# Symmetric matrices of a cross-attention kernel: their transposes go from TensorE to the transfer queue

## The edit

The banks are no longer copied whole. ScalarE reads the small columns of sums into `ms` and rounds the 128 x 128 matrices, times 2 S_M, to a 16-bit high part `ah`, now after the normalising and the high half of the rows of tile L+4 (before, for a batch that ends within a tile, ahead of them). VectorE reads the same banks for the low rest `al`, behind the statistics of step L+2, and halves it. The queue of transfers transposes `ah` and `al` into `ahT` and `alT`; GpSimd and VectorE combine them into the low part of the symmetric matrix. The products use `ah` and that low part. The eight TensorE transposes a batch, the symmetric addition, and the splitting of its result are gone. The first product into a bank now also waits for VectorE's read (`k_al`). In the query stage the reciprocal of the ratio and its product come later in the order.

```diff
@@ transfers
+                def key_matrix_turn(b):
+                    sp.wait_ge(k_ah, len(MM) * b + len(MM))
+                    wait(sp, k_u, 2 * b)
+                    sp.dma_start_transpose(out=ahT..., in_=ah[:, b % 2]...).then_inc(k_aht, 16)
+                    sp.wait_ge(k_alh, b + 1)
+                    sp.dma_start_transpose(out=alT..., in_=al).then_inc(k_alt, 16)
...
@@ GpSimd
-                def key_m_low(b, g):
...
+                def key_turned_less_high(b, g):
+                    pool.wait_ge(k_aht, 16 * b + 16)
+                    nc.gpsimd.tensor_tensor(half_of(ahT, g), half_of(ahT, g), half_of(ah[:, b % 2]..., g), ALU.subtract).then_inc(k_d1, 1)
+                def key_lows(b, g):
+                    pool.wait_ge(k_alt, 16 * b + 16)
+                    nc.gpsimd.tensor_tensor(half_of(alT, g), half_of(alT, g), half_of(al, g), ALU.add).then_inc(k_d2, 1)
...
@@ TensorE
                     if first:
                         wait(pe, k_mev, b)
+                        wait(pe, k_al, len(MM) * b)
...
-                def key_turn_m(b, g):
...
-                    for n in range(HH):
-                        last = nc.tensor.transpose(UU[:, n * D:n * D + D], msb[:, g * HH + n, 2:RC], ident[:, :])
...
                 def key_apply(b, g):
-                    pe.wait_ge(k_ml, 2 * b + g + 1)
+                    pe.wait_ge(k_sl, 2 * b + g + 1)
...
@@ ScalarE
                 def key_m_out(b):
...
+                    for g, bank in enumerate(MM):
+                        hs = heads_of(g)
+                        high = bank[:, 0:(hs.stop - hs.start) * MC]...[:, :, 2:RC]
+                        nc.scalar.activation(ah[:, b % 2, hs, :], high, ACT.Copy, scale=S_A).then_inc(k_ah, 1)
+                def key_sums_out(b):
...
+                        nc.scalar.activation(ms[:, hs, 0:2], sums[:, :, 0:2], ACT.Copy, scale=S_M)
+                        last = nc.scalar.activation(ms[:, hs, 2:6], sums[:, :, RC:MC], ACT.Copy, scale=S_M)
                     last.then_inc(k_mev, 1)
-                def key_m_high(b, g):
...
                     if T - 2 in straddles:
                         key_tail_rows(T - 2)
-                        key_m_out(pieces[T - 2][0][0])
                     if there(T + 2):
                         key_normalise(T + 2)
                         key_high(T + 2)
+                    for b in ended(T - 2):
+                        key_sums_out(b)
+                        key_m_out(b)
...
@@ VectorE
-                def key_symmetric(b, g):
...
+                def key_m_low(b, g):
+                    if g == 0:
+                        wait(dve, k_d2, 2 * b)
+                    dve.wait_ge(k_ah, len(MM) * b + g + 1)
...
+                    nc.vector.scalar_tensor_tensor(out=al..., in0=bank..., scalar=S_A, in1=ah[:, b % 2, hs, :],
+                                                   op0=ALU.mult, op1=ALU.subtract).then_inc(k_al, 1)
+                def key_half_low(b):
+                    dve.wait_ge(k_al, len(MM) * b + len(MM))
+                    nc.vector.tensor_scalar(al, al, 0.5, None, ALU.mult).then_inc(k_alh, 1)
+                def key_symmetric_low(b, g):
+                    dve.wait_ge(k_d1, 2 * b + g + 1)
+                    dve.wait_ge(k_d2, 2 * b + g + 1)
+                    nc.vector.scalar_tensor_tensor(out=half_of(ahT, g), in0=half_of(ahT, g), scalar=0.5, in1=half_of(alT, g), ...).then_inc(k_sl, 1)
...
                     for g in range(2):
-                        for b in ended(T - 4 - g):
-                            key_symmetric(b, g)
+                        for b in ended(T - 6 - g):
+                            key_symmetric_low(b, g)
                         for b in ended(T - 7 - g):
                             key_u_low(b, g)
...
                     key_stats(T, 1)
+                    for b in ended(T - 2):
+                        for g in range(len(MM)):
+                            key_m_low(b, g)
+                        key_half_low(b)
```

More of the change, by code:

```diff
@@ L34 @@
 S_U = 2.0 ** -10
+S_A = 2.0 * S_M
 U_SCALE = S_M * S_Q * S_U
@@ L347, in build @@
         cv.at = at_qs
-        cv.at = at_qs
         kx = cv.f16(H * MC).rearrange("p (h m) -> p h m", h=H)
-        mh = cv.f16(HD).rearrange("p (h d) -> p h d", h=H)
-        ml = cv.f16(HD).rearrange("p (h d) -> p h d", h=H)
+        ah = cv.f16(2 * HD).rearrange("p (b h d) -> p b h d", b=2, h=H)
+        ms = cv.f32(H * 6).rearrange("p (h k) -> p h k", k=6)
         assert cv.at <= at_qc
@@ L358, in build @@
         cv.at = at_qch
-        msb = cv.f32(H * MC).rearrange("p (h m) -> p h m", h=H)
+        al, ahT, alT = (cv.f16(HD) for n in range(3))
         after_msb = cv.at
@@ L363, in build @@
         assert cv.at == at_cin
-        k_kq, k_turned, k_sym = sem("k_kq"), sem("k_turned"), sem("k_sym")
+        k_kq = sem("k_kq")
         k_ld = [sem(f"k_ld{t}") for t in range(CB)]
@@ L368, in build @@
         (k_xhat, k_hi, k_lo, k_proj, k_stats, k_sq, k_ss, k_nrm, k_rt, k_rc,
-         k_khi, k_klo, k_part, k_parts, k_rden, k_rstep, k_r, k_m, k_mev, k_sum, k_u, k_uev, k_uel, k_mh, k_ml, k_kq1) = (sem("k_" + n) for n in (
+         k_khi, k_klo, k_part, k_parts, k_rden, k_rstep, k_r, k_m, k_mev, k_sum, k_u, k_uev, k_uel, k_kq1, k_ah, k_al, k_alh, k_aht, k_alt, k_d1, k_d2, k_sl) = (sem("k_" + n) for n in (
              "xhat hi lo proj stats sq ss nrm rt rc "
-             "khi klo part parts rden rstep r m mev sum u uev uel mh ml kq1").split())
+             "khi klo part parts rden rstep r m mev sum u uev uel kq1 ah al alh aht alt d1 d2 sl").split())
         K_PR, MM, UU = (banks[0], banks[3], banks[4], banks[1]), (banks[2], banks[5], banks[6]), banks[7]
@@ L405, in one, with heads_of, half_of @@
             return slice(b, b + 1)
+        def heads_of(g):
+            return slice(g * MB, min(g * MB + MB, H))
+        def half_of(v, g):
+            return v[:, g * HW:g * HW + HW]
         def batch(b):
@@ L592, in key_turn @@
                     sp.dma_start_transpose(out=xTl[:, slot(T), :, 0:n], in_=xhl[0:n, slot(T), :]).then_inc(k_th[slot(T)], 16)
+                def key_matrix_turn(b):
+                    sp.wait_ge(k_ah, len(MM) * b + len(MM))
+                    wait(sp, k_u, 2 * b)
+                    sp.dma_start_transpose(out=ahT.rearrange("p (h d) -> p h d", h=H),
+                                           in_=ah[:, b % 2].rearrange("p h d -> p (h d)")).then_inc(k_aht, 16)
+                    sp.wait_ge(k_alh, b + 1)
+                    sp.dma_start_transpose(out=alT.rearrange("p (h d) -> p h d", h=H), in_=al).then_inc(k_alt, 16)
                 def key_step(T):
@@ L614, in key_step @@
                         query_hat_turn(QT - 1)
+                    for b in ended(T - 6):
+                        key_matrix_turn(b)
                 over_tiles_of_keys(key_step)
@@ L617, in _ @@
                     key_turn(T)
+                    for b in ended(T - 4):
+                        key_matrix_turn(b)
                 for T in (NKT - 2, NKT - 1):
@@ L637, in stack_rank_rows @@
                         sp.dma_start(rs[part * FR:part * FR + FR, g, :], rows_of[src, half, :]).then_inc(ld_rs[stack_of(g)], 16)
+                key_matrix_turn(NB - 1)
                 def out_step(i, k, groups):
@@ L811, in query_step @@
                         query_hat_low(i - 1, 1 - k)
+                        query_ratio(i - 1, 1 - k)
                     if 4 <= i < 4 + CH:
@@ L844, in key_step @@
                         key_sum_out(b)
-                    for g in range(2):
-                        for b in ended(T - 5 - g):
-                            key_m_low(b, g)
+                    for b in ended(T - 4):
+                        key_turned_less_high(b, 0)
+                    for b in ended(T - 5):
+                        key_turned_less_high(b, 1)
+                        key_lows(b, 0)
+                    for b in ended(T - 6):
+                        key_lows(b, 1)
                     if T in (NKT - 4, NKT - 3):
@@ L879, in out_step @@
                         pool.wait_ge(x_wol, H)
-                        key_m_low(NB - 1, 0)
-                        key_m_low(NB - 1, 1)
+                        for g in range(2):
+                            key_turned_less_high(NB - 1, g)
+                            key_lows(NB - 1, g)
                 over_out_tiles(out_step)
@@ L981, in key_apply @@
                         pe.wait_ge(q_ht[1], hats_turned(QT - 2))
+                        pe.wait_ge(corr_dve, LESS_COLUMNS[1])
                     if g == 0:
-                        pe.wait_ge(k_sym, 2 * b + 2)
+                        wait(pe, k_uel, 2 * b)
                     elif b < NB - 2:
@@ L988, in key_apply @@
                         h, dst = g * HH + n, products_of(b, g)[:, n * NQ:n * NQ + NQ]
-                        nc.tensor.matmul(dst, mh[:, h, :], qh[:, h, at], start=(n == 0), stop=False, skip_group_check=True)
```

(61 more changed lines are left out.)

24 lines of the change are left out of this document (4 added, 20 removed).

## The computation

```python
x = x + xattn(_layernorm(x), ctx, ctx, ...)      # x: 32 x 100 x 512, ctx: 32 x 722 x 512
x = x + _layernorm(x) @ W[idx] + b[idx]
...
f_q, f_k, f_v = (proj(q), proj(k), proj(v))      # layer norm, then 512 -> 8 heads of 128; here k is v
dots = jnp.einsum('hqnd,hqmd->hqnm', f_q, f_k)
cosine_sim = dots / (qn[..., :, None] * kn[..., None, :])
var_component = jnp.einsum('hqn,hqm->hqnm', q_ratio, k_ratio)
mixed = cw * cosine_sim + vw * cov_component + ww * var_component
out = jnp.einsum('hqnm,hqmd->hqnd', mixed, f_v)
```

## Where the time went without the edit

| | |
|---|---|
| time, median of 3 runs | 1644.84 us (1644.78 to 1645.64) |
| profiled execution: its time, its span | 1643.7 us, 1642.0 us |
| granted clock of TensorE | 0.999 |
| busy: TensorE, VectorE, ScalarE, GpSimd | 97%, 82%, 74%, 70% |
| TensorE's transposes of `msb`: number, from, to | 256, 268.0 us, 1427.0 us |
| TensorE waiting in 300 to 1300 us before the projections' matmuls | 0.7 us |
| VectorE, 300 to 1300 us: idle before the squares' sum, before the low parts, before the statistics | 52.2, 29.7, 9.6 us |
| ScalarE, 300 to 1300 us: idle before the high parts, for VectorE, for TensorE | 34.1, 20.8 us |
| VectorE's low rest of the applied product, 128 x 400 out of a bank | 523 ns |

### Profiler output for the unedited kernel

One profiled execution on the slowest core, in us unless ns is written; L12 is line 12 of the kernel. 1 busy time (PEld: TensorE's weight loads), 2 busy tenths in 40 slices (PEclk: granted clock), 3 DMA queues, 4 the chain that ended last, 5 costly groups with the idle time before them and its releaser, 6 DMA issues.

```text
span 1642.0 us, 38402 instructions
## 1 busy us (share of the span) xinstructions
PE 1596.4 (97%) x10831; PEld 880.4 (54%) x10831; DVE 1339.7 (82%) x5428; ACT 1215.0 (74%) x3463; POOL 1146.7 (70%) x3057
## 2 busy tenths in 40 slices
PE   5998899999999999999999999999999999999999
PEld 3443455555555555555555555555555555544444
DVE  7897988898888888888888888888888888744444
ACT  6787877787888888888888888888888888522222
POOL 6788767787777877877877778778778778522221
PEclk9999999999999999999999999999999999999999
DMA  5877853333333433333333333343333333033333
GB/s 186 175 145 146 150 104 72 76 86 74 83 78 79 85 78 84 81 82 84 80 81 82 84 78 83 81 81 85 79 82 85 78 83 70 20 100 99 96 97 96
DMA packets 344866, 150.56 MB, mean 92 GB/s; under 512 B 308322, under 2 KB 309245, under 8 KB 344656
## 3 DMA queue, kind: packets, MB, share of 16 engines
q1 hardware_dynamic: 340908, 141.30, 38.9%
q10 hardware_dynamic: 3748, 6.82, 1.1%
HBM read 67.16 MB, written 6.55 MB: 45 GB/s over the span
## 4 chain that ended last, share of the span: by engine, by line
PE 77%; POOL 10%; issue 5%; DVE 4%; ACT 2%; DMA 1%; POOLq 0%; SPq 0%; ACTq 0%; DVEq 0%
PE bank L234 19%; PE bank L236 19%; PE bank L235 19%; PE bank L957 5%; PE bank L959 5%; POOL acc_q L660 2%; POOL scratch L676 2%; PE bank L973 1%; DVE scratch L1665 1%; PE bank L1006 1%; PE bank L1015 1%; PE bank L1007 1%; DVE hb L248 1%; DMA scratch<-scratch 1%; POOL scratch L665 1%
## 5 line engine op out<-in xcount | busy, mean ns | idle before, releaser
L234 PE MATMUL bank<-wh,scratch 128*128 128x512 f16 (+1 forms) x1656 | 628.6, 380 | 13.0 <-DVE scratch L1611 4.7
L236 PE MATMUL bank<-wh,scratch 128*128 128x512 f16 (+1 forms) x1656 | 628.3, 379 | 0.0
L235 PE MATMUL bank<-wl,scratch 128*128 128x512 f16 (+1 forms) x1656 | 628.1, 379 | 0.0
L1314 ACT ACTIVATE scratch<-bank,rc 128x128 f16<-128x128 f32 (+2 forms) x1456 | 396.2, 383 | 66.5 <-DVE rc L1655 44.4
L1665 DVE SCALAR_TENSOR_TENSOR scratch<-bank,rc,scratch 128x128 f16<-128x128 f32 (+2 forms) x1456 | 389.8, 341 | 40.9 <-ACT scratch L1314 40.9
L248 DVE BATCH_NORM_STATS2 hb<-bank 128x6 f32<-128x128 f32 (+1 forms) x1656 | 345.9, 278 | 11.5 <-PE bank L236 9.4
L236 PEld LDWEIGHTS bank<-wh,scratch 128*128 128x128 f16 (+1 forms) x1656 | 165.2, 100 | 192.9 <-issue 0.8
L234 PEld LDWEIGHTS bank<-wh,scratch 128*128 128x128 f16 (+1 forms) x1656 | 165.0, 100 | 176.3 <-issue 12.8
L235 PEld LDWEIGHTS bank<-wl,scratch 128*128 128x128 f16 (+1 forms) x1656 | 165.2, 100 | 151.1 <-issue 1.0
L689 POOL TENSOR_TENSOR scratch<-xh,scratch 128x512 f16<-128x512 f32 (+1 forms) x182 | 210.5, 1156 | 21.3 <-ACT scratch L1290 21.3
L957 PE MATMUL bank<-scratch 128*128 128x132 f16 (+3 forms) x1616 | 204.5, 220 | 3.8 <-POOL scratch L711 2.6
(11 more groups left out here) (275 smaller groups left out, 2694.9 us busy)
## 6 DMA issues: line engine op xcount, KB each, us to landing
scratch<-in_ctx_dram SPq DMA_DIRECT2D x181, 256.0 KB, 2.9
scratch<-in_x_dram SPq DMA_DIRECT2D x50, 256.0 KB, 2.9
scratch<-scratch SPq DMA_TRANSPOSE x462, 2.4
out_dram<-scratch ACTq DMA_DIRECT2D x25, 256.0 KB, 2.3
qu<-in_L_xattn_w_in_dram SPq DMA_DIRECT2D x4, 512.0 KB, 7.6
qu<-in_L_xattn_w_out_dram SPq DMA_DIRECT2D x1, 2048.0 KB, 11.6
qu<-in_L_ffn_W_dram SPq DMA_DIRECT2D x1, 1024.0 KB
qu<-scratch SPq DMA_TRANSPOSE x50, 3.4
```

The lines of the kernel that those rows point to most:

```text
L234: nc.tensor.matmul(bank[0:n, :], hi, w_hi, start=start, stop=False, skip_group_check=True)
L235: nc.tensor.matmul(bank[0:n, :], hi, w_lo, start=False, stop=False, skip_group_check=True)
L236: return nc.tensor.matmul(bank[0:n, :], lo, w_hi, start=False, stop=stop, skip_group_check=True)
L1314: last = nc.scalar.activation(kh[0:n, k, h, 2:RC], bank[0:n, n_h * D:n_h * D + D], ACT.Copy, scale=rc[0:n, k, h:h + 1])
```

## Measured

Run time went up by 7.5%.

The changed kernel takes 1769.4 us (median of 4 runs, 1766.8 to 1769.8) against 1645.2 us before: a ratio of 1.075, 95% interval 1.073 to 1.077, 124 us slower.

A forecast was written before the change was run, and what follows sets the result against it. TensorE was taken to bound the key stage, with the ring of VectorE and ScalarE hardly slower. To the 1645.2 us before, the ring's delay adds about 11 us, less 1 us at the tail: 1655 us, range 1630 to 1679.

The forecast's parts named there:

- GpSimd's four operations have time: Key stage: GpSimd's new operations on the transposed halves, like the transfers, have time; no cost was counted for them.
- The ring of VectorE and ScalarE: Key stage, behind TensorE: one turn a tile, 6.34 us; near 36.1 us a batch before, some 37.5 us with the change.
- The 11 us forecast for the ring: Key stage: the ring's delay reaches TensorE at once, 0.3 to 0.4 us a batch over 31 batches.
- The transposes: Key stage on TensorE: 64 groups of four at 0.43 us are removed, 27.5 us, the most that can be won.
- The tail: End of the kernel, after the batches: 1 us less.
- The strongest way to the other side: Key stage: bank reads overlap the ring better, it stays near 36.5 us a batch, time 1626 us; faster had 0.29.

## Looking back

### Why the prediction was wrong

It was wrong in size: 1655 us with a range to 1679 us, and 1769.4 us measured. The direction, slower, was right, but the greater part of the loss came from a cost that the prediction put at nothing.

**The step that failed: "GpSimd's four operations have time".** With all four left out, the changed kernel took 1662.0 us in place of 1769.4 us. That is the main cause: 107 us of the 124 us. Their result came late, VectorE stood 94.5 us in 61 waits for it, and VectorE is one of the two engines that set the pace. VectorE and ScalarE form a ring: once a tile each waits for the other, and one turn takes 6.23 us where TensorE needs 6.09 us for the tile. So VectorE's delay went on to TensorE: TensorE's waits for VectorE's low parts of the rows rose from 2.7 us to 61.1 us.

Why it came late: GpSimd was 70% busy before, and the four operations of 1.15 us replace two of 1.12 us, 2.4 us more a batch. That looked like room. But 70% is the average of the whole run; between 400 and 1200 us GpSimd was 78% busy (627.4 of 800 us). And it works through one tile's step in order. A step without any of the four occupies it for 5.2 us, since its small dependent operations start about 0.3 us apart though each is busy for only 0.2 us; with two of them behind it the step took 7.46 us, against the ring's 6.23 us. Over a whole batch there was room, by an estimate from these rows: 5.67 steps of 5.23 us, the four operations and 0.5 us of small sums make 34.7 us, and the ring alone takes 38.1 us. In the steps in which the operations stood there was none.

Moved one step earlier on GpSimd the operations cost 53.5 us less (1715.9 us), because VectorE's wait for GpSimd fell by 58.5 us. One a step they cost about the same (1718.7 us, 40.0 us of waits in place of 39.9 us). With VectorE's use of them put later as well it was 1713.4 us, and now TensorE waited 65.6 us for VectorE. The last 50 us came back in none of the three orders. With the operations one step earlier, 38.1 of these 53.9 us are VectorE's waits for GpSimd and some 9 us are VectorE's 64 combinations, 827 ns each in place of 690 ns. How much of them is GpSimd's load and how much the lengthening of operations of the two engines that overlap, and whether another order hides them, is open.

**The ring of VectorE and ScalarE: the mechanism right, the size by luck.** I put it at 37.5 us a batch. The terms that I named, 5.67 turns of 6.2 us, 1.5 us of VectorE's bank reads, 0.5 us of waiting for ScalarE and 0.5 us of combinations, add up to 37.7 us, and counted from the 36.1 us that I gave for the ring before they would be 38.6 us. Without GpSimd's operations a batch took 38.12 us: 5.67 turns of 6.23 us, 1.94 us for the reads with their wait, 0.83 us for the combinations. And the batch before was 37.47 us, not "some 37": from there my own ring of 37.5 us would have cost nothing, and the forecast would have been the time before. Measured, the ring costs 0.65 us a batch in place of my 0.3 to 0.4 us. The sum without GpSimd's operations was to be 1655 us and is 1662.0 us: 18 us lost in 28 batches, 8.3 us won ahead of them (the query stage, below) and 8.7 us lost behind them (the tail, below). The 11 us forecast for the ring were too few by about what the query stage gave back.

**The transposes: the ceiling was right, and never reached.** The 64 groups of four transposes at 0.43 us, 27.5 us of TensorE's time, went. TensorE was no longer the slowest, so none of it shows.

**A part that I left out: the query stage.** The diff also moves a reciprocal on VectorE and its product on GpSimd. Alone in the kernel before, these moves gave 8.5 us (1635.3 us in place of 1643.8 us): VectorE had waited 12.2 us in 14 waits for GpSimd's variance terms there, and waits 3.6 us with the moves. It is a wait of the same kind as the one that sank the key stage, VectorE's for a result that GpSimd makes late in its order, for another result.

**The tail: wrong.** I expected 1 us less. From ScalarE's last copy for a tile in which a batch ends to the first output addition it took 127.5 us before and 144.8 us after; three batches at 4.15 us more explain 12.4 us of the 17.3 us, and some 5 us are the tail's own. Without GpSimd's four operations it still took 136.2 us, 8.7 us more than before, of which the slower batches explain 2 us. So a loss of the tail's own stands without them; it was not taken apart.

**The strongest way to the other side,** a ring of 36.5 us a batch and 1626 us, did not come about: even with VectorE's reads cut to two columns and without GpSimd's operations the kernel took 1642.1 us.

### What to carry to other kernels

An engine that is 70% busy may have no room. Take the busy share of the stage in question, not of the whole run, and measure how long one step of the engine's program occupies it, from first start to next start where it has no idle time, not the sum of its busy times; add the new work to the very step in which it will stand. When work is moved off the bottleneck to two or three other engines, check each hand-over: who wants the result, how early in its step, and how late in the giver's step it is made. An engine that works in order stops everything behind that one wait. Where several engines run at nearly the pace of the bottleneck, taking time off the bottleneck gains only the distance to the next of them, some 1 us of 37 here by the estimate ahead of the run; no run measured it.

### What the runs showed of the hardware

Operations of VectorE and GpSimd that overlap can lengthen each other. VectorE's combination of two 128 x 512 tiles of 16 bits, both in SBUF, took 678 ns (median) in the kernel without GpSimd's four operations, 768 ns in the changed kernel, and 954 ns where it stood later in VectorE's step. A single one of 1.39 us, of that last kernel, started at 878.57 us between these two GpSimd operations:

```profile
878.37 1.04 POOL L741 TENSOR_TENSOR scratch<-scratch,cf 128x512 f16<-128x512 f16 x1
879.37 0.66 POOL L729 TENSOR_TENSOR rsm<-rsm 128x8 f32<-128x8 f32 x1
```

The one of 128 x 512 had begun 0.2 us before VectorE's and kept its usual 1.04 us; the one of 128 x 8 began 0.8 us after VectorE's and took 0.66 us in place of 0.20 us. The Trainium skill, page "SBUF — State Buffer", section "SBUF: two separate sides", calls the pair of ports that the two engines share an "exclusive lock": whichever starts first holds it for its whole instruction and the other waits. A VectorE operation with two SBUF inputs takes part in this against a GpSimd operation that reads SBUF. The order and the lengths in these rows agree: each time the later one is the longer. They do not show the ports themselves.

The transfers' transposes were not what the new results waited for. Two more a batch, each of 128 x 1024 in 16 bits, raised the count on the queue from 462 to 526 at a median of 2.5 us from issue to landing in place of 2.4 us; without GpSimd's operations, VectorE's combination had no idle time ahead of it, though it then waits for the transfers alone. TensorE's own waits for the transposed rows rose from 4.4 us in 6 waits to 11.7 us in 15 (12.2 us without GpSimd's operations). Whether the shared queue or the changed order of the engines caused that was not separated.
